# Router logits of a pre-norm decoder layer: all blocks into one accumulator by block and expert, turned once

### What is the reference?

```python
x = x + _L0_attn_ref(_layernorm(x), ...)
x = x + _L0_xattn_ref(ctx_1024, _layernorm(x), ...)
x = x + _L0_ffn_ref(_layernorm(x), Wg, W1, W2)

def _L0_ffn_ref(x, Wg, W1, W2):          # x: 128 x 64 x 128 f32, Wg: 128 x 8
    T = B * S                            # 8192 tokens
    cap = max(1, T // E)                 # E = 8 experts, 1024 tokens each
    xt = x.reshape(T, D)
    logits = xt @ Wg
    probs = jax.nn.softmax(logits, axis=-1)
    _, top_idx = jax.lax.top_k(probs.T, cap)
    ...                                  # each token gets one expert
    for e in range(E):
        gate = jnp.where(tok2exp == e, weights, 0.0)
        h = jax.nn.gelu(xt @ W1[e], approximate=False) @ W2[e]
        out = out + gate[:, None] * h
```

### Which lines change?

- The norm of a tile goes straight into the big buffer `xn`, from which TensorE transposes. `xn_now`, the copy and its semaphore are gone.
- The router weights stand in a zeroed buffer `w_lane` of 16 times 136 columns, eight columns of weights at the start of each 136. The 128 columns from `b * 128` on then hold the weights in columns 8b to 8b + 7 and zeros elsewhere. GpSimd zeroes the buffer and copies the weights in.
- The projection of block b uses these 128 columns as its stationary side. All 16 accumulate into the one bank `lane_ps`, where block b's logits land in partitions 8b to 8b + 7.
- After the last block ScalarE evacuates the bank once, TensorE turns it by four 128 x 128 transposes, and the softmax reads its result in PSUM. The 16 row evacuations, the 64 small transposes and the 16 evacuations of logits are gone.
- The loops over blocks on the three engines are written out.

```diff
-        xn_now = [sb(f"r_xn_now{i}", [P, BLOCK, D]) for i in range(2)]
-        row = [sb(f"r_row{i}", [E, BLOCK * P]) for i in range(2)]
+        w_lane = sb("w_lane", [P, BLOCKS * (P + E)])
+        lane_sb = sb("lane_sb", [P, HI * P])
...
-        logit_ps = [pb(f"logit_ps{i}", [P, BLOCK, E]) for i in range(2)]
+        logit_ps = [pb("logit_ps", [P, HI, P])]
...
         @block.gpsimd
         def _(pool):
+            pool.memset(w_lane[:, :], 0.0).then_inc(s_zero, 1)
             pool.memset(mhalf[:, :], -0.5).then_inc(s_mh, 1)
             pool.wait_ge(s_mh, 1)
+            pool.wait_ge(s_zero, 1)
+            pool.wait_ge(s_w, 16)
+            pool.tensor_copy(w_lane[:, :].rearrange("p (b c) -> p b c", c=P + E)[:, :, 0:E],
+                             w_g[:, :].unsqueeze(1).to_broadcast([P, BLOCKS, E])).then_inc(s_spread, 1)
...
-            def evacuate_row(b, par):
-                act.wait_ge(s_row, b + 1)
-                after(act, s_lg, b - 1)
-                act.activation(row[par][:, :], row_ps[par][0:E, :], ACT.Copy).then_inc(s_rowe, 1)
-
-            def take_logits(b, par):
-                act.wait_ge(s_lg, b + 1)
-                act.activation(logits[:, bass.ds(b * BLOCK, BLOCK), :], logit_ps[par][:, :, :], ACT.Copy).then_inc(s_lge, 1)
-
-            evacuate(0, 0)
-            evacuate(1, 1)
-            evacuate_row(0, 0)
-            with act.Fori(1, BLOCKS // 2) as i:
-                for par in range(2):
-                    b = i * 2 + par
-                    evacuate(b, par)
-                    evacuate_row(b - 1, 1 - par)
-                    take_logits(b - 2, par)
-            evacuate_row(BLOCKS - 1, 1)
-            take_logits(BLOCKS - 2, 0)
-            take_logits(BLOCKS - 1, 1)
+            for b in range(BLOCKS):
+                evacuate(b, b % 2)
+            act.wait_ge(s_row, BLOCKS)
+            act.activation(lane_sb[:, :], lane_ps[:, :, :].rearrange("p h t -> p (h t)"), ACT.Copy).then_inc(s_sideways, 1)
...
             def transpose(b, par):
                 pe.wait_ge(s_ln, b + 1)
                 after(pe, s_xTe, b - 1)
                 for t in range(BLOCK):
-                    mm = pe.transpose(xT_ps[par][:, t, :], xn_now[par][:, t, :], ident)
+                    mm = pe.transpose(xT_ps[par][:, t, :], xn[:, b * BLOCK + t, :], ident)
                 mm.then_inc(s_xT, 1)
 
             def project(b, par):
 
                 pe.wait_ge(s_xTe, b + 1)
-                after(pe, s_rowe, b - 1)
-                pe.matmul(row_ps[par][0:E, :], w_g[:, :], xT[par][:, :, :].rearrange("d t c -> d (t c)"),
-                          start=True, stop=True).then_inc(s_row, 1)
-
-            def turn(b, par):
-
-                pe.wait_ge(s_rowe, b + 1)
-                after(pe, s_lge, b - 1)
-                passed(pe, s_passed_p)
-                for t in range(BLOCK):
-                    mm = pe.transpose(logit_ps[par][:, t, :], row[par][:, t * P:t * P + P], ident[0:E, 0:E])
-                mm.then_inc(s_lg, 1)
+                pe.matmul(lane_ps[:, :, :].rearrange("p h t -> p (h t)"), w_lane[:, b * P:b * P + P],
+                          xT[par][:, :, :].rearrange("d t c -> d (t c)"),
+                          start=(b == 0), stop=(b == BLOCKS - 1)).then_inc(s_row, 1)
...
             transpose(0, 0)
+            pe.wait_ge(s_spread, 1)
+            for b in range(1, BLOCKS):
+                transpose(b, b % 2)
+                project(b - 1, (b - 1) % 2)
             project(BLOCKS - 1, 1)
...
+            pe.wait_ge(s_sideways, 1)
+            for h in range(HI):
+                mm = pe.transpose(logit_ps[0][:, h, :], lane_sb[:, h * P:h * P + P], ident)
+            mm.then_inc(s_lg, 1)
...
-            def normalise(b, par):
-                after(dve, s_xT, b - 1)
-                for t in range(BLOCK):
...
+            def normalise(b):
+                for t in range(b * BLOCK, b * BLOCK + BLOCK):
+                    ins = dve.tensor_scalar(xn[:, t, :], x_all[:, t, :], sh["mean3"][:, t:t + 1], sh["rstd3"][:, t:t + 1],
                                             ALU.subtract, ALU.mult)
                 ins.then_inc(s_ln, 1)
-                dve.wait_ge(s_ln, b + 1)
-                dve.tensor_copy(xn[:, bass.ds(b * BLOCK, BLOCK), :], xn_now[par][:, :, :]).then_inc(s_kept, 1)
...
-            dve.wait_ge(s_lge, BLOCKS)
-            link(dve.tensor_reduce(tmax[:, :], logits[:, :, :], AX.X, ALU.max))
-            dve.tensor_tensor(logits[:, :, :], logits[:, :, :], by_tile(tmax[:, :]), ALU.subtract).then_inc(s_shift, 1)
+            dve.wait_ge(s_lg, 1)
+            raw = logit_ps[0][:, :, :].rearrange("p h (l e) -> p (h l) e", e=E)
+            link(dve.tensor_reduce(tmax[:, :], raw, AX.X, ALU.max))
+            dve.tensor_tensor(logits[:, :, :], raw, by_tile(tmax[:, :]), ALU.subtract).then_inc(s_shift, 1)
```

More of the change, by code:

```diff
@@ L1024, in router @@
         total_ps = pb("total_ps", [P, TILES, E])
-        row_ps = [x[:, :, :].rearrange("p t e -> p (t e)") for x in (rank_ps, total_ps)]
         ident = cst[:, C_IDENT:C_IDENT + P]
@@ L1040, in router @@
         s_row = sem("r_row")
-        s_rowe = sem("r_rowe")
+        s_sideways = sem("r_sideways")
+        s_zero = sem("r_zero")
+        s_spread = sem("r_spread")
         s_lg = sem("r_lg")
-        s_lge = sem("r_lge")
-        s_kept = sem("r_kept")
         s_moved = sem("r_moved")
@@ L1117, in evacuate @@
                 act.activation(xT[par][:, :, :], xT_ps[par][:, :, :], ACT.Copy).then_inc(s_xTe, 1)
-            def evacuate_row(b, par):
-                act.wait_ge(s_row, b + 1)
-                after(act, s_lg, b - 1)
-                act.activation(row[par][:, :], row_ps[par][0:E, :], ACT.Copy).then_inc(s_rowe, 1)
-            def take_logits(b, par):
-                act.wait_ge(s_lg, b + 1)
-                act.activation(logits[:, bass.ds(b * BLOCK, BLOCK), :], logit_ps[par][:, :, :], ACT.Copy).then_inc(s_lge, 1)
-            evacuate(0, 0)
-            evacuate(1, 1)
-            evacuate_row(0, 0)
-            with act.Fori(1, BLOCKS // 2) as i:
-                for par in range(2):
-                    b = i * 2 + par
-                    evacuate(b, par)
-                    evacuate_row(b - 1, 1 - par)
-                    take_logits(b - 2, par)
-            evacuate_row(BLOCKS - 1, 1)
-            take_logits(BLOCKS - 2, 0)
-            take_logits(BLOCKS - 1, 1)
+            for b in range(BLOCKS):
+                evacuate(b, b % 2)
+            act.wait_ge(s_row, BLOCKS)
+            act.activation(lane_sb[:, :], lane_ps[:, :, :].rearrange("p h t -> p (h t)"), ACT.Copy).then_inc(s_sideways, 1)
             act.wait_ge(s_shift, 1)
             act.activation(logits[:, :, :], logits[:, :, :], ACT.Exp).then_inc(s_exp, 1)
-            act.wait_ge(s_kept, BLOCKS)
+            act.wait_ge(s_ln, BLOCKS)
             def move(n, u, again):
@@ L1161, in _ @@
         def _(pe):
-            pe.wait_ge(s_w, 16)
             def transpose(b, par):
@@ L1173, in project @@
                 pe.wait_ge(s_xTe, b + 1)
-                after(pe, s_rowe, b - 1)
-                pe.matmul(row_ps[par][0:E, :], w_g[:, :], xT[par][:, :, :].rearrange("d t c -> d (t c)"),
-                          start=True, stop=True).then_inc(s_row, 1)
-            def turn(b, par):
-                pe.wait_ge(s_rowe, b + 1)
-                after(pe, s_lge, b - 1)
-                passed(pe, s_passed_p)
-                for t in range(BLOCK):
-                    mm = pe.transpose(logit_ps[par][:, t, :], row[par][:, t * P:t * P + P], ident[0:E, 0:E])
-                mm.then_inc(s_lg, 1)
-            transpose(0, 0)
[L1189 to L1200, removed]
+                pe.matmul(lane_ps[:, :, :].rearrange("p h t -> p (h t)"), w_lane[:, b * P:b * P + P],
+                          xT[par][:, :, :].rearrange("d t c -> d (t c)"),
+                          start=(b == 0), stop=(b == BLOCKS - 1)).then_inc(s_row, 1)
+            transpose(0, 0)
+            pe.wait_ge(s_spread, 1)
+            for b in range(1, BLOCKS):
+                transpose(b, b % 2)
+                project(b - 1, (b - 1) % 2)
             project(BLOCKS - 1, 1)
-            turn(BLOCKS - 2, 0)
-            turn(BLOCKS - 1, 1)
+            pe.wait_ge(s_sideways, 1)
+            for h in range(HI):
+                mm = pe.transpose(logit_ps[0][:, h, :], lane_sb[:, h * P:h * P + P], ident)
+            mm.then_inc(s_lg, 1)
             pe.wait_ge(s_prob, 1)
@@ L1243, in _ @@
             dve.wait_ge(s_mean, 1)
-            def normalise(b, par):
-                after(dve, s_xT, b - 1)
-                for t in range(BLOCK):
-                    x = x_all[:, bass.ds(b * BLOCK + t, 1), :].rearrange("p o d -> p (o d)")
-                    at = bass.ds(b * BLOCK + t, 1)
-                    ins = dve.tensor_scalar(xn_now[par][:, t, :], x, sh["mean3"][:, at], sh["rstd3"][:, at],
+            def normalise(b):
+                for t in range(b * BLOCK, b * BLOCK + BLOCK):
```

(11 more changed lines are left out.)

### What did one profiled run look like?

One profiled execution on the slowest core, in us unless ns is written; L12 is line 12 of the kernel. 1 busy time (PEld: TensorE's weight loads), 2 busy tenths in 40 slices (PEclk: granted clock), 3 DMA queues, 4 the chain that ended last, 5 costly groups with the idle time before them and its releaser, 6 DMA issues. The chain is left out here.

```text
span 866.2 us, 34355 instructions
## 1 busy us (share of the span) xinstructions
PE 616.4 (71%) x13101; PEld 462.5 (53%) x13101; DVE 648.0 (75%) x1776; ACT 506.1 (58%) x1049; POOL 562.5 (65%) x548
## 2 busy tenths in 40 slices
PE   7778999999988889889989988693011000099991
PEld 3556767767666666666766766441010000088980
DVE  6668888899988889899999988786986222167761
ACT  4546777778777777787877877363000344166550
POOL 5827888888888778878878876200001777447774
PEclk9879999999999999999999999797555555589996
DMA  8961000000000100010000300000000222255550
GB/s 232 319 174 31 2 0 0 0 0 0 0 2 17 28 19 17 14 26 15 14 26 15 93 18 3 2 1 0 0 0 6 104 104 105 72 152 162 161 142 21
DMA packets 50487, 45.41 MB, mean 52 GB/s; under 512 B 13209, under 2 KB 45411, under 8 KB 50428
## 3 DMA queue, kind: packets, MB, share of 16 engines
q1 hardware_dynamic: 45052, 31.94, 13.7%
q0 software_dynamic: 5376, 12.66, 4.2%
HBM read 22.41 MB, written 22.68 MB: 52 GB/s over the span
## 5 line engine op out<-in xcount | busy, mean ns | idle before, releaser
L899 POOL TENSOR_TENSOR logit<-logit,top 128x1024 f32<-128x1024 f32 x128 | 243.7, 1904 | 35.2 <-DVE top L743 35.1
L622 ACT ACTIVATE probT<-probT_ps 128x512 f32<-128x512 f32 x256 | 139.3, 595 | 94.7 <-PE probT_ps L464 93.8
L743 DVE TENSOR_REDUCE top<-logit 128x16 f32<-128x1024 f32 x128 | 156.0, 1219 | 3.3
L464 PE MATMUL probT_ps<-cst,logit 128*128 128x128 f32 x1024 | 141.3, 282 | 9.4 <-ACT logit L617 8.4
L1101 POOL DMA_INDIRECT slots<-record,slot_of x64 | 61.7, 964 | 129.1 <-DVE record L1387 109.9
L617 ACT ACTIVATE logit<-logit 128x1024 f32<-128x1024 f32 x128 | 135.8, 1061 | 1.2 <-POOL logit L899 1.2
L464 PEld LDWEIGHTS probT_ps<-cst,logit 128*128 128x128 f32 x1024 | 112.7, 143 | 42.8 <-issue 34.9
L477 PEld LDWEIGHTS out_ps<-v_bd,probT 128*32 128x32 f32 x8192 | 83.4, 110 | 63.3 <-issue 44.5
L477 PE MATMUL out_ps<-v_bd,probT 128*32 128x18 f32 x8192 | 96.8, 187 | 21.0 <-issue 10.0
L1481 POOL DMA_INDIRECT out<-res,token x72 | 71.0, 986 | 38.0 <-DVE res L1584 19.4
L1497 PE MATMUL f_xT_ps<-cst,f_record 128*128 128x128 f32 x72 | 22.1, 306 | 102.3 <-DMA f_record<-slots 101.6
(11 more groups left out here) (206 smaller groups left out, 1171.8 us busy)
## 6 DMA issues: line engine op xcount, KB each, us to landing
slots<-empty SPq DMA_DIRECT2D x1, 9288.0 KB, 38.4
f_record<-slots SPq DMA_DIRECT2D x72, 129.0 KB
ctx_in<-in_ctx SPq DMA_DIRECT2D x16, 256.0 KB, 2.6
w<-in_L_ffn_W SPq DMA_DIRECT2D x16, 128.0 KB, 2.5
out<-res,token POOLq DMA_INDIRECT x72, 2.3
slots<-record,slot_of POOLq DMA_INDIRECT x64, 2.5
cst<-in_cst SPq DMA_DIRECT2D x1, 924.0 KB, 7.8
x_all<-in_x SPq DMA_DIRECT2D x2, 256.0 KB, 3.5
```

What stands on the lines that cost most here:

```text
L464: mm = pe.transpose(probT_ps[:, m, :], logit[2 * w + t][:, 2 * m:2 * m + 2, :], ident)
L622: act.activation(probT[t][:, 4 * half:4 * half + 4, :], probT_ps[:, 4 * half:4 * half + 4, :], ACT.Copy).then_inc(s_pTe, 1)
L743: dve.tensor_reduce(top[2 * w + t][:, :], logit[2 * w + t][:, :, :], AX.X, ALU.max).then_inc(s_top, 1)
L899: pool.tensor_tensor(logit[2 * w + t][:, :, :], logit[2 * w + t][:, :, :], top[2 * w + t][:, :].unsqueeze(2).to_broadcast([P, HEADS, SEQ]) ...
```

### How long did it take before?

| | |
|---|---|
| measured, median of 3 runs | 869.85 us (869.74 to 871.62) |
| the profiled execution's own time | 868.04 us |
| its span | 866.2 us |
| busy over the span: PE, DVE, ACT, POOL | 71%, 75%, 58%, 65% |
| first instructions of the router program | 556.0 us |
| PE busy, 556 to 560 / 560 to 563 / 563 to 580 | 1.09 / 2.75 / 17.00 us |
| granted TensorE clock there | 0.50 / 0.50 / 0.99 to 1.00 |
| DVE busy, 563 to 580 | 14.3 us |

### What was expected?

The prediction took TensorE to set the pace where the change acts. Its terms, -4.6 - 0.4 + 0.9 = -4.1 us, gave 865.7 us, range 863.2 to 868.3.

### What happened to the run time?

Faster: a run takes 0.91% less time than it did.

The kernel after takes 862.04 us (median of 4 runs, 860.93 to 862.5) against 869.80 us before on the same chip: a ratio of 0.9909, 95% interval 0.9887 to 0.9931, so 7.8 us less (5.9 to 9.8). The profiled execution took 860.93 us, with a span of 859.1 us; before it was 868.04 and 866.2 us. The two spans differ by 7.1 us.

A forecast was written before the change was run, and what follows sets the result against it.

The forecast's parts named there:

- TensorE bounds the stage: Where the change acts, TensorE was said to set the pace, so what is won there should reach the end whole.
- The small transposes cost 0.33 us a round: On TensorE, taking them out of each block was to save 0.33 us, counted 14 times: 4.6 us.
- The projection's weight loads: On TensorE, growing from 8 to 128 columns was to cost up to 0.1 us per block, 0.9 us in all.
- A copy less between the first blocks: Writing the norm straight into the big buffer was to save a copy between the first blocks, 0.4 us.
- The tail is as long as before: From last projection to first reduction, 2.45 us before, nothing was to be won or lost.
- The zeroing of the wide weights: On GpSimd, it was to take about 2.0 to 2.2 us and be done before the first projection.
- The risk that the unrolled code is fetched in some eight pieces: On three engines, each fetch would stall its engine a microsecond, ending at about 873 us; any slower result had chance 0.04.

### Why the gain was larger than predicted

The change made the kernel 7.8 us faster (862.04 against 869.80 us). The prediction had 4.1 us, a time of 865.7 us in a range from 863.2 to 868.3. The main cause of the gain: TensorE sets the pace of the stage, and its round over a block fell from 1.88 to 1.30 us, 14 times over. 0.33 us of that are the four small transposes that are gone. The other 0.25 us come from the very thing that was booked as a cost, the projection's stationary side grown from 8 to 128 columns. With all stationary sides of the round full, TensorE issues the next group's first weight load behind the running matmul (0.42 us ahead of its own matmul for the transposes). With an 8-column one among them, its own first load and that of the group behind it are issued only with their own matmuls. Two more runs bear this out. With 120 columns the round was 1.29 to 1.30 us. And with small matmuls put back that have a full stationary side and 8 moving columns, the projection still took 0.86 us up to them. What in the engine holds a load of another shape back, no run shows.

- **TensorE bounds the stage, and the gain goes through to the end: right.** With ScalarE's two copies per block put back and TensorE left alone, the round stayed at 1.30 us and the kernel took 863.9 us, on a chip where the kernel before took 871.7. The stage became 8.2 us shorter, the span 7.1 us.
- **The small transposes cost 0.33 us a round, 14 rounds, 4.6 us: right in size beside 8-column weights.** The round was 1.88 us before and 1.54 us with the turns gone and 8 columns kept. That is 0.34 us a round, 4.7 us. Put back beside full weights they cost 0.49 us a round, since they then expose loads that were hidden. So the two parts of the change are not additive: wide weights with the turns kept in place give a round of 1.79 us, 0.09 us less than before, and without the turns 0.25 us less.
- **The projection's weight loads, now 128 columns wide instead of 8, cost up to 0.1 us in each block, 0.9 us in all: wrong, also in sign.** This is the step that failed. With 8 stationary columns and everything else as in the kernel after, the round was 1.54 us, and with 128 columns 1.30 us: a gain of 0.245 us, 3.4 us over 14 rounds. That kernel was 5.1 us faster than the one before on its chip (866.7 against 871.7 us, one run), not 7.8. The term was off by 3.4 + 0.9 = 4.3 us, more than the whole miss of 3.7 us. The prediction added the loads' busy times (0.10 against 0.30 us for two). It didn't look at when a load starts against its matmul. In the trace before, the load row of each group starts at the time of its first matmul. After, the transposes' load starts 0.42 us ahead.
- **A copy less between the first blocks, 0.4 us: right in the main.** From the first transposes to those of the third block it took 3.70 instead of 4.25 us, 0.55 us less. With 8 stationary columns and the copy gone it took 3.93 us. So 0.32 us are the copy's, and the other 0.23 us are again the wide weights'.
- **The tail is as long as before: right.** From the last projection to the first reduction it took 2.50 us after and 2.45 before.
- **The zeroing of the wide weights, 2.0 to 2.2 us on GpSimd, is done before the first projection: right in time, but it was not free.** It took 1.91 us, and the weights were in place at 558.96, the first projection started at 561.86. The sum had no term for what it does to others. Meanwhile VectorE's copy of four means per partition, 0.17 us before, took 0.58 us, and the first transposes started 3.25 instead of 2.83 us after the stage's start, 0.42 us later. The copy ended at 558.55, 0.03 us after the zeroing (556.61 + 1.91 = 558.52).
- **The risk that the unrolled code is fetched in some eight pieces, each with a stall of a microsecond, and the time ends at 873 us: it did not come.** No run shows such a stall; the profile's queue for instructions moved 40 packets after and 39 before. TensorE's rounds follow each other at 1.30 us without a gap. The loops had not been a cost to TensorE either. The kernel before had its first pair of rounds written out, and it ran at the same 1.88 us as those in the loop.

The terms as measured (-4.7 for the turns, -3.4 for the wide weights in the rounds, -0.55 between the first blocks, +0.42 at the start, +0.05 in the tail) add up to the stage's -8.2 us.

On weight loads the Trainium skill, in "TensorE: Matmul & The Clock Gate", section "Architectural detail: the array is 16× 32×32, not 1× 128×128", says that TensorE's queue can pull a weight load ahead of matmuls in flight. The traces agree: 0.42 us ahead. In the section "The mechanism" of its third part the page allows this where the load goes to other row groups (strips of 32 rows of the array) or to a background weight buffer. Its list there is narrower: it says that loads overlap with running matmuls only where their row groups differ. Against the list the measurement decides. The early loads are those of full 128-row stationary sides behind full 128-row matmuls, and the load of a side with 8 rows was the one that came late (the projection took 0.95 us up to the group of such loads, and 0.86 us up to a group of full ones).

On the slow copy the Trainium skill, in "SBUF — State Buffer", section "Who interferes with whom", says that VectorE in some of its modes shares a pair of ports with GpSimd, and that whoever comes first keeps it for the whole instruction. The copy that ends with the zeroing agrees with this in all seven traces that have the zeroing (0.57 to 0.58 us in each). That the ports are the cause is not shown: the zeroing was not moved.

### What carries over to other kernels?

Look at when a weight load starts, not only at how long it is. If the load rows of a group start with its first matmul, that load is exposed. Here a stationary side of a different extent (8 columns, or 8 rows) between full ones was enough to expose its own load and that of the group behind it. Padding a small stationary side with zeros up to the full array can then be faster, though its two loads take 0.30 instead of 0.10 us. Taking out the last odd shape of a loop can be worth more than the time of its own instructions: 0.49 us a round for turns of 0.35 us. And the zeros have to be written: a small copy on VectorE took 0.41 us longer beside that write.

### What did the runs show of the hardware that was not expected?

- The time of a round of four full transposes and one projection of 512 columns in f32, at the full clock (granted clock 1.00), by the projection's stationary columns: 1.54 us with 8, 1.29 to 1.30 us with 120, 1.30 us with 128. Where between 8 and 120 the step lies was not tried.
- A group of four 128 x 128 transposes takes 0.43 us up to the next group where its first load and the next group's are issued early, and 0.58 to 0.59 us where neither is. A projection of 512 moving columns takes 0.86 us up to the next group where that group's first load is issued early, and 0.95 to 0.96 us where it is not.
- A semaphore increment by TensorE between two groups of matmuls costs nothing that the trace shows (1.79 us a round with and without).
- VectorE's copy of 4 elements per partition took 0.57 to 0.58 us beside a GpSimd memset of 1.91 us and ended 0.03 us after it; without the memset it took 0.17 us.
